# A two-layer graph network on one core: in the first layer, a third gathered tile per round comes from on-chip columns and TensorE adds the gathered rows

**Profiler page.** One profiled execution on the slowest core, in us unless ns is written; L12 is line 12 of the kernel. 1 busy time (PEld: TensorE's weight loads), 2 busy tenths in 40 slices (PEclk: granted clock), 3 DMA queues, 4 the chain that ended last, 5 costly groups with the idle time before them and its releaser, 6 DMA issues.

```text
span 3793.6 us, 90159 instructions
## 1 busy us (share of the span) xinstructions
PE 2694.6 (71%) x15378; PEld 2224.0 (59%) x15379; DVE 1792.8 (47%) x12141; ACT 1658.9 (44%) x10374; POOL 2833.9 (75%) x3068
## 2 busy tenths in 40 slices
PE   5565566666555666665678898888877788878887
PEld 4443344444334444443467788777777777777776
DVE  4244444444444444444445445444544454454453
ACT  3244444444444444444364444444444444444442
POOL 7777777777777777777577777777777777777776
PEclk9777777777777766667667776777788877787786
DMA  5222222222222222222232222222222222222221
GB/s 125 55 55 54 54 54 54 54 54 55 54 54 54 54 54 54 55 53 55 67 92 53 52 51 52 55 52 51 54 53 52 51 56 52 51 52 56 51 56 42
DMA packets 193084, 213.47 MB, mean 56 GB/s; under 512 B 82587, under 2 KB 145410, under 8 KB 193034
## 3 DMA queue, kind: packets, MB, share of 16 engines
q0 software_dynamic: 94464, 145.29, 19.2%
q1 hardware_dynamic: 98570, 67.62, 6.4%
HBM read 202.98 MB, written 9.60 MB: 56 GB/s over the span
## 4 chain that ended last, share of the span: by engine, by line
POOL 66%; issue 24%; PE 5%; DMA 2%; DVE 1%; POOLq 1%; SPq 1%; ACT 0%; DVEq 0%; ACTq 0%
POOL g L676 65%; PE bank L801 2%; PE bank L790 1%; DMA g<-x_rows,idx 1%; PE bank L779 1%; SPq L414 0%; PE bank L770 0%; DMA g<-in_x_dram,idx 0%; POOL shared_f L689 0%; POOLq L674 0%; PE bank L916 0%; POOLq L669 0%; DMA x_rows<-shared_f 0%; PE bank L834 0%; POOLq L672 0%
## 5 line engine op out<-in xcount | busy, mean ns | idle before, releaser
L676 POOL DMA_INDIRECT g<-in_x_dram,idx x1480 | 1399.0, 945 | 452.1 <-issue 434.7
L676 POOL DMA_INDIRECT g<-x_rows,idx x1472 | 1389.8, 944 | 451.5 <-issue 432.0
L449 ACT COPY xgT<-spare 96x4 uint8 x8832 | 912.7, 189 | 277.7 <-issue 263.5
L449 DVE COPY xgT<-spare 96x4 uint8 x8832 | 687.9, 193 | 719.0 <-issue 718.9
L801 PEld LDWEIGHTS bank<-onehot,g 128*96 128x96 f32 x6272 | 898.7, 239 | 125.4 <-issue 114.7
L801 PE MATMUL bank<-onehot,g 128*96 128x96 f32 x6272 | 903.6, 323 | 11.3 <-DVE aggA L1262 11.3
L790 PE MATMUL bank<-V_s,hT 97*128 97x96 f32 x3136 | 558.1, 340 | 317.6 <-DVE g L1286 217.4
L790 PEld LDWEIGHTS bank<-V_s,hT 97*128 97x128 f32 x3136 | 508.5, 248 | 380.0 <-DVE g L1286 252.2
L769 PE MATMUL bank<-be_rows,pick 128*128 128x384 bf16 x392 | 165.1, 421 | 662.2 <-DVE g L1286 479.3
L1286 DVE TENSOR_TENSOR g<-bank,g 128x384 f32<-128x384 f32 x600 | 327.9, 547 | 619.9 <-DMA g<-in_x_dram,idx 349.2
L1075 ACT ACTIVATE hT<-bank,cols 96x512 f32<-96x512 f32 x392 | 267.6, 683 | 764.5 <-PE bank L779 755.0
(11 more groups left out here) (111 smaller groups left out, 1221.4 us busy)
## 6 DMA issues: line engine op xcount, KB each, us to landing
gx<-x_rows SPq DMA_DIRECT2D x3072, 0.4 KB
gx<-in_x_dram SPq DMA_DIRECT2D x2816, 0.4 KB
ea<-in_edge_attr_dram SPq DMA_DIRECT2D x196, 128.0 KB
g<-in_x_dram,idx POOLq DMA_INDIRECT x1480
g<-x_rows,idx POOLq DMA_INDIRECT x1472
ea<-in_edge_attr_dram SPq DMA_DIRECT2D x196, 68.0 KB
shared<-in_x_dram SPq DMA_DIRECT2D x25, 187.5 KB
shared<-in_x_dram SPq DMA_DIRECT2D x12, 384.0 KB, 4.2
```

The lines of the kernel that those rows point to most:

```text
L449: last = self.copy(xgT_bytes[:, to:to + 4], xT_bytes[:, ds(col, 4)])
L676: nc.gpsimd.indirect_dma_start(out=g[:, u, j * D:(j + 1) * D], out_offset=None, in_=table[:, :], in_offset=bass.IndirectOffsetOnAxis(ap=id ...
```

**Starting point.**

- time, median of 3 runs: 3796.05 us (3793.49 to 3798.65)
- the profiled execution's own time: 3795.73 us
- its span: 3793.6 us
- TensorE (PE) busy: 2694.6 us (71%)
- VectorE (DVE) busy: 1792.8 us (47%)
- ScalarE (ACT) busy: 1658.9 us (44%)
- GpSimd (POOL) busy: 2833.9 us (75%)
- gathers of the first layer, of the second: 1480, 1472
- chain that ended last: POOL 66%, issue 24%, PE 5%, DMA 2%
- mean granted clock of TensorE: 0.74 of full speed

**Task.**

```python
def layer0(x, src, dst, edge_attr, We, be, W1, b1, W2, b2, gamma, beta):   # edge_attr: 200000 x 32
    msg = relu(x[src] + edge_attr @ We + be)
    aggr = segment_sum(msg, dst, num_segments=x.shape[0])
    h = relu((x + aggr) @ W1 + b1) @ W2 + b2
    h = (h - mean(h, 0)) * rsqrt(var(h, 0) + 1e-5) * gamma + beta
    return relu(h)

def layer1(x, src, dst, edge_attr, W1, b1, W2, b2, Ws, bs, Wn, bn):        # edge_attr: 200000 x 17
    w = relu(edge_attr @ W1.T + b1) @ W2.T + b2
    agg = segment_sum(w * x[src], dst, num_segments=x.shape[0])
    return relu(x @ Ws.T + bs + agg @ Wn.T + bn)

x = layernorm(x + layer0(...))
x = layernorm(x + layer1(...))
```

**Modification.** In the first layer, from round 5 on, the last tile of block 3 is no longer gathered either; it is copied as columns, by VectorE (40 of its 128) and ScalarE (88). SyncE fetches 76 single rows a round in place of 64. VectorE's column copies per round go from 96 to 168 and ScalarE's from 96 to 140, in two groups per block each. The gathered rows are added to the edge product by TensorE, as a product with the identity into the same bank, and so are the copied columns; VectorE's add is gone and ScalarE's relu reads the bank. The edge product of a block is made before its rows have landed, and a block is aggregated one step later. VectorE copies a block's target numbers for the far window only when there is one. In both layers the one-hot window is 80 nodes wide and not 96. The second layer is the same otherwise.

```diff
-    WINDOW = 96
+    WINDOW = 80
+    THIRD_U = 3
+    SHORT = ((COL_U, ROW_U, THIRD_U), (COL_U, ROW_U))
+    DVE_FIRST = {0: ((2, 0, 20), (2, 20, 20)), 1: ((0, 0, 24), (0, 24, 20)),
+                 2: ((0, 44, 24), (0, 68, 20)), 3: ((0, 88, 20), (0, 108, 20))}
+    ACT_FIRST = {2: ((1, 76, 20), (1, 96, 12)), 3: ((1, 108, 20), (2, 40, 16)),
+                 0: ((2, 56, 20), (2, 76, 16)), 1: ((2, 92, 20), (2, 112, 16))}
...
-    SP_PARTS = (16, 16, 16, 16)
+    SP_PARTS = ((20, 20, 20, 16), (16, 16, 16, 16))
... (GpSimd's gather)
-                        for j in range(TILES - (columns and u in (COL_U, ROW_U))):
+                        for j in range(TILES - (columns and u in SHORT[layer])):
... (TensorE)
-            def features0(b, u, s):
-                pe.wait_ge(eaT_ready, s + (RING + 1))
+            def start_features0(b, u):
+                pe.wait_ge(eaT_ready, b + (RING + 1))
                 for h in range(2):
-                    pe.wait_ge(joined, s * 2 + (RING + h - 1))
+                    pe.wait_ge(msg_ready, b * 2 + (RING + h - 1))
                     nc.tensor.matmul(ps_feat[h][:, 0:HALF * D], pick3[:, :], be_rows[:, :], start=True, stop=False)
                     nc.tensor.matmul(ps_feat[h][:, 0:HALF * D], eaT[:, u % 2, h * P:(h + 1) * P], We_diag[:, :],
-                                     start=False, stop=True).then_inc(feat_made, 1)
+                                     start=False, stop=False)
+
+            def add_rows0(t, u, h):
+                short = h == 1 and u in SHORT[0] and not (isinstance(t, int) and t < COL_FROM[0])
+                tiles = HALF - short
+                pe.wait_ge(rows_in[u][h], gathered(0, t, h, u, short))
+                last = nc.tensor.matmul(ps_feat[h][:, 0:tiles * D], ident[:, :], g[:, u, h * HALF * D:(h * HALF + tiles) * D],
+                                        start=False, stop=not short)
+                if short:
+                    to = ps_feat[h][:, tiles * D:HALF * D]
...
+                        nc.tensor.matmul(to, ident[0:SP_ROWS[0], :], gx[0:SP_ROWS[0], :], start=False, stop=False).then_inc(gx_free, 1)
...
+                    last = nc.tensor.matmul(to, xgT[:, n, :], ident[0:D, 0:D], start=False, stop=True)
+                last.then_inc(feat_made, 1)
...
+            def edges0():
...
+                    for u in range(RING):
+                        b = t * RING + u
+                        add_rows0(t, u, 0)
+                        turn(t, u + 2)
...
+                            aggregate(t * RING + (u - 1), (u - 1) % RING, t * RING + (u - 1), lo, hi, msg_ready)
+                        add_rows0(t, u, 1)
+                        start(t, u + 1)
...
+                        chunk_steps(0, t, u)
... (ScalarE)
+                def message(b, u, h):
+                    half = g[:, u, h * HALF * D:(h + 1) * HALF * D]
+                    act.wait_ge(feat_made, b * 2 + (RING + h + 1))
+                    nc.scalar.activation(half, ps_feat[h][:, 0:HALF * D], ACT.Relu).then_inc(msg_ready, 1)
...
+                        message(b, u, 0)
+                        turned(t, u + 2)
+                        message(b, u, 1)
+                        take_columns(t, u)
... (VectorE)
+                def take_columns0(t, u):
...
+                    for tile, first, count in DVE_FIRST[u]:
+                        last = columns.issue(tile, t + (u > 0), first, count)
+                    if u == 0:
+                        last.then_inc(third_cols_dve, 1)
+                    if u == RING - 1:
+                        last.then_inc(first_cols_in, 1)
...
-                        if before:
-                            nc.vector.tensor_copy(rel_far[:, :], rel_of(b - 1)).then_inc(rel_set, 1)
...
-                        join(t, u, s, plain)
-                        nc.vector.tensor_copy(idx[:, u, :], src_all[:, ds((b + RING) * TILES, TILES)]).then_inc(idx_ready, 1)
-                        if before:
+                        if layer:
+                            join(t, b, u, s)
+                            next_indices(b, u)
+                        if not (first and u == 0):
...
                             finish(b - 1, s - 1, lo, hi)
+                        if layer == 0:
+                            dve.wait_ge(feat_made, b * 2 + (RING + 2))
+                            dve.sem_inc(dve_waited, 1)
+                            next_indices(b, u)
```

More of the change, by code:

```diff
@@ L89, in gnn_two_layers_kernel @@
     ROW_BYTES = D * 4
-    SP_PARTS = (16, 16, 16, 16)
-    SP_ROWS = sum(SP_PARTS)
-    assert RING * (DVE_COLS + ACT_COLS) == P and SP_ROWS + RING * MIXED_COLS == P
+    SP_PARTS = ((20, 20, 20, 16), (16, 16, 16, 16))
+    SP_ROWS = tuple(sum(parts) for parts in SP_PARTS)
+    assert RING * (DVE_COLS + ACT_COLS) == P and SP_ROWS[1] + RING * MIXED_COLS == P
+    assert sum(n for step in (DVE_FIRST, ACT_FIRST) for parts in step.values() for _, _, n in parts) == 3 * P - SP_ROWS[0]
     EPS = 1e-5
@@ L259, in gnn_two_layers_kernel @@
         row_tbl_in = sem("row_tbl_in")
-        gx_in_sp = [sem(f"gx_in_sp{n}") for n in range(len(SP_PARTS))]
+        gx_in_sp = [sem(f"gx_in_sp{n}") for n in range(RING)]
         gx_in_cols = sem("gx_in_cols")
@@ L408, in issue @@
                     self.eng.sem_inc(self.waited, 1)
-                before, count = sum(self.parts[:part]), self.parts[part]
+                before, count = sum(self.parts[layer][:part]), self.parts[layer][part]
                 self.issued += 1
@@ L419, in column_round, with rows_landed, columns_free @@
             return r + COL_LEAD[layer]
-        def columns_free(layer, r):
-            return r * RING + (layer * BLOCKS + COL_SLOT[layer] + 1)
+        def rows_landed(layer, r, part):
+            count = 16 * SP_PARTS[layer][part]
+            before = layer * (ROUNDS - COL_FROM[0]) * 16 * SP_PARTS[0][part]
+            return r * count + (before + (1 - COL_FROM[layer]) * count)
+        def columns_free(r):
+            return r * RING + (BLOCKS + COL_SLOT[1] + 1)
         def gathered(layer, t, h, u, short):
             full, less = 16 * HALF, 16 * (HALF - 1)
[L428 to L433, removed]
+            before = layer * ROUNDS * full
+            if layer and h == 1 and u in SHORT[0]:
+                before = COL_FROM[0] * full + (ROUNDS - COL_FROM[0]) * less
+            if short:
+                return t * less + (before + COL_FROM[layer] * (full - less) + less)
+            return t * full + (before + full)
         class SingleColumns:
@@ L603, in edges @@
                 one_round(ROUNDS - 1)
-                for part in range(1, len(SP_PARTS)):
+                for part in range(1, RING):
                     single.issue(table_bytes, layer, ROUNDS - 1, part)
@@ L792, in features1, with aggregate @@
                     last.then_inc(feat_made, 1)
-            def aggregate(u, s, lo, hi, messages_ready):
+            def aggregate(b, u, s, lo, hi, messages):
                 def window(of):
@@ L846, in chunk_last, with chunk_steps @@
                     last.then_inc(ck_out_made, 1)
-            def edges(layer, F, stages, messages_ready):
+            def chunk_steps(layer, t, u):
+                if u in (1, 2):
+                    with pe.If(rounds.due() >= rounds.next_chunk() + 1):
+                        c = rounds.due_chunk()
+                        n = c + layer * CHUNKS
+                        if u == 1:
+                            chunk_first_product(layer, c, n, t + 1 if isinstance(t, int) and t < XT_ROUNDS else XT_GROUPS)
+                        if u == 2:
+                            chunk_last(layer, n)
+                            rounds.chunk_done()
@@ new lines, in chunks_left, with exists, turn, start @@
+            def chunks_left(layer):
+                pe.wait_ge(agg_added, RING + (layer + 1) * BLOCKS)
+                with pe.If(rounds.next_chunk() < CHUNKS):
+                    with pe.Fori(rounds.next_chunk(), CHUNKS) as c:
+                        n = c + layer * CHUNKS
+                        chunk_first_product(layer, c, n)
+                        chunk_last(layer, n)
+            last_lo, last_hi = pe.alloc_register("pe_last_lo"), pe.alloc_register("pe_last_hi")
+            def edges0():
+                rounds.start_layer()
+                def exists(t, v):
+                    return not (isinstance(t, int) and t * RING + v >= BLOCKS)
+                def turn(t, v):
+                    if exists(t, v):
+                        turn_edges(v % RING, t * RING + v, t + v // RING, F0)
+                def start(t, v):
+                    if exists(t, v):
+                        start_features0(t * RING + v, v % RING)
+                def one_round(t):
+                    first = isinstance(t, int) and t == 0
+                    if not first:
+                        pe.reg_mov(last_lo, rounds.table[RING - 1])
+                        pe.reg_mov(last_hi, rounds.table[2 * RING - 1])
+                    rounds.load(t)
```

(192 more changed lines are left out.)

94 lines of the change are left out of this document (48 added, 46 removed).

**Outcome.** New time over old: 0.9851, so faster.

The changed kernel takes 3739.31 us, median of 4 runs (3737.85 to 3741.19), against 3795.9 us (3793.49 to 3798.65) for the kernel before: 56.6 us less, a ratio of 0.9851 with a 95% interval of 0.9834 to 0.9868. The forecast was 3742 us, range 3734 to 3770 us.

What follows compares the result with a forecast made beforehand. GpSimd, issuing gathers back to back, was taken to set the pace in both layers; 44 gathers fewer at 1.247 us save 55 us, 3796 - 55 = 3741 us, plus 1 us for small waits: 3742 us, range 3734 to 3770 us.

Steps and rivals of the forecast that it cites:

- the helpers: First layer: engines taking over the tile (VectorE, ScalarE, TensorE, SyncE) cost nothing if under 9.04 us per block.
- VectorE's share: First layer: copies 6.8 us, one-hot 0.8, index copy, window add, waits; some 8.3 us per block, nearest to the limit.
- The copies: VectorE, first layer: 42 column copies per block at 0.161 us each with register loads and branches, 6.8 us.
- ScalarE's copies: First layer: 35 per block at 0.133 us, 4.7 us; about 6.1 us with two relus and the transposed copy.
- TensorE was put at 7.2 to 8.6 us a block: First layer: two added products per block on top of 5.6 us of existing work.
- The added products: TensorE, first layer: two 384-wide products more per block, 0.81 to 1.49 us each.
- What the forecast took as unchanged: TensorE, first layer: its existing work, 357.60 / 600 x 9.35 = 5.6 us per block.
- The narrower window: Second layer and stretch between layers: nothing removed from their path, so the window is worth nothing there.
- The strongest way to be slower: VectorE's serial step takes 9.6 us, pacing the first layer: 3840 us; chance of slower by over 0.2%: 0.07.
- The size of the gain: First layer: 44 gathers fewer at 1.247 us, 55 us off the path; 1 us added back for waits.
- The 1 us that the forecast added for new small waits: Whole kernel: added to the sum of 3741 us, giving 3742 us.

**Why the prediction was right.**

**The main cause: GpSimd issues 44 gathers fewer, at 1.25 us each.** GpSimd sets the pace of both layers; 44 x 1.25 = 55 us, and 56.6 us were measured. Two runs show it from both sides. The kernel before with only that gather left out, and none of the columns, TensorE adds or later aggregate, took 3738.7 us, as fast as the whole change at 3739.3 us. The changed kernel with only that gather put back, and all its other new work kept, took 3792.5 us, ratio 0.9993 (0.9983 to 1.0002) to the kernel before.

**The prediction held the helpers to be free as long as each stays under the new block of 9.04 us. Right.** With one gather more left out of the changed kernel the block shrank to 8.75 us and the time fell by the full 55.5 us, to 3683.8 us, so no helper was at its limit in the change.

**VectorE's share was put at 8.3 us per block. Measured 8.0 to 8.1, but with other parts, so the near hit is partly luck.** The copies were overpriced: 0.161 us each was taken from before, and after it was (147.1 + 97.1) / 1848 = 0.132 us, or 5.5 us a block and not 6.8. The idle time ahead of the copies is nearly the same per block, 2.0 us before and 2.2 us after, and is now spread over 42 copies in place of 24. In exchange a cost came that was not foreseen: once a round VectorE stands still for 4.2 us before its first instruction, the one-hot. Timeline of VectorE in the kernel after, at the start of a round:

```profile
1053.59 0.82 DVE L1482 TENSOR_TENSOR onehot<-bank,rel_all 128x640 f32<-128x640 f32 x1 [4.22 <-issue]
1054.34 0.23 DVE L1398 TENSOR_TENSOR aggA<-bank,aggA 96x80 f32 x1
1055.01 0.17 DVE L1471 COPY idx<-src_all 128x8 int32 x1 [0.44 <-DVE aggA L1398]
```

Eleven such stalls took 47.0 us of 400, 1.07 us a block. In the kernel before, the first instruction of a round waited too, but 1.0 us:

```profile
DVE rel_far L1331 <- issue: 9.9, 10, 1.0
```

From 900 to 1300 us of the kernel after, the instruction queue (q14, with packets, MB and share of the 16 engines) moves data, where the kernel before has no such row in its stretch:

```profile
q14 instruction: 55, 0.45, 0.4%
```

55 packets in 11 rounds is 5 per round, 0.041 MB. Three of the five come with the stall. From 1049.00 us, 0.4 us before the stall above begins, to its end at 1053.59 us the row is

```profile
q14 instruction: 3, 0.02, 2.1%
```

and it is the same for the stall one round earlier (1014.00 to 1018.48 us: 3 packets), with 2 in the 30.5 us between the two. The row does not name the engine whose instructions move. The reading is that VectorE's loop body, grown from 96 to 168 copies with addresses from registers, is loaded anew at the jump back to its start. The Trainium skill, "Runtime: NRT & Kernel Launch", section "Instruction fetch mechanics", says that a taken branch to a target outside what is held forces a fetch before execution goes on. The trace agrees, with 4.2 us per jump; no run took the body's length alone as its variable, so the link is argued and not shown. Here it costs nothing, since 1.07 us fit into VectorE's room.

**ScalarE's copies were put at 0.133 us each. Measured 0.128** ((155.6 + 43.4) / 1555).

**TensorE was put at 7.2 to 8.6 us a block. Measured 6.3** (415.57 us of 600, or 69%, times 9.06 us), below the range. The added products were priced rightly: the gathered rows cost 85.0 us in 400, 1.9 us a block, where 1.6 to 3.0 were forecast. What the forecast took as unchanged is what shrank, because the granted clock rose from 0.75 to 0.89 in the first layer: one instruction of the edge product took 648 ns before and 546 ns after. The edge product, the bias product, the one-hot products and the turning of the edges took 5.8 us a block before and 4.9 us after. The narrower one-hot has little part in it: with 96 nodes in the otherwise unchanged kernel TensorE was busy for 410.34 us of the same 600. The rows of the gathered rows' products (the 85.0 us) and of the one-hot products, 900 to 1300 us:

```profile
L798 PE MATMUL bank<-g,ident 128*128 128x384 f32 x110 | 59.1, 624 | 90.5 <-DMA g<-in_x_dram,idx 90.4
L798 PE MATMUL bank<-g,ident 128*128 128x288 f32 x66 | 25.9, 476 | 31.6 <-DMA g<-in_x_dram,idx 31.6
L846 PE MATMUL bank<-onehot,g 128*96 128x80 f32 x704 | 81.1, 279 | 0.0
```

**The narrower window was put at nothing for the second layer and the stretch between the layers. Right for the time**: with 96 in place of 80 nodes in both layers the changed kernel took 3737.5 us, no slower. What it did to TensorE's clock was not forecast.

**The strongest way to be slower** was VectorE at 9.6 us a block. It needed 1.5 us less than that.

**The size of the gain.** Forecast 54 us, measured 56.6. The 1 us that the forecast added for new small waits did not show in the times: the change and the kernel that only leaves the gather out lie 0.6 us apart. The last gather of the first layer starts 54.5 us earlier in the profiled executions. The other 2 us are not resolved, as the runs of before lie between 3792.65 and 3798.78 us.

**What to carry to other kernels.**

Where one engine issues back to back and the same number of times in every stretch, price a change by the count of instructions that it takes from that engine, and price the helpers only against the new, shorter period. Check both halves with two cheap kernels: leave the bottleneck's instruction out with nothing in its place (here 3738.7 us), and put it back with all the new work kept (here 3792.5 us). To learn whether the next step would also pay, leave one more out (here 3683.8 us, the full 55.5 us again).

**What the runs showed of the hardware.**

- The width of the one-hot moves the granted clock of TensorE in the second layer, with no effect on the time. At 80 nodes the stretch of 2440 to 3040 us has a granted clock of 0.65 and TensorE busy for 554.23 us; at 96 nodes, in the otherwise identical kernel, 0.75 and 493.26 us. The two other kernels with 80 nodes show 0.66 and 0.65 there, the two of the older form with 96 nodes 0.78. So TensorE shows as busier (92% and not 82%) with less work in it, because more of it ran at the lower of its two levels (1.2 and not 2.4 GHz). Why less work per block brings the lower clock is open. The Trainium skill, "TensorE: Matmul & The Clock Gate", Part 1, says that the gate follows how busy the engine has been; taken by the busy share these rows show the opposite order, with 92% busy at 0.65 against 82% at 0.75. But the busy share itself grows as the clock falls, and taken by the work, 80 columns against 96 in each of a block's eight one-hot products, the order is the page's; no run tells which of the two counts.
- In the first layer the clock went the other way, 0.75 to 0.89, with the same narrower window, and it was 0.90 with the wide one, 0.86 with the gather put back and 0.73 in the kernel before with the gather left out. The four kernels in which TensorE adds the rows and makes the next block's products early have the higher clock there, whatever the window; which part of that new form raises it was not tried.
- A VectorE loop with 168 copies addressed by registers stands still for about 4.2 us per pass before its first instruction, and the instruction queue moves 5 packets a pass, 3 of them around that time. The loop with 96 such copies stands still for 1.0 us, and the queue moves nothing.
